# Depthwise convolution and input projection as nine-tap TensorE products

**Profiler page.** One profiled execution on the slowest core, in us unless ns is written; L12 is line 12 of the kernel. 1 busy time (PEld: TensorE's weight loads), 2 busy tenths in 40 slices (PEclk: granted clock), 3 DMA queues, 4 the chain that ended last, 5 costly groups with the idle time before them and its releaser, 6 DMA issues. The chain is left out here.

```text
span 8402.8 us, 167778 instructions
## 1 busy us (share of the span) xinstructions
PE 5892.6 (70%) x64808; PEld 3631.1 (43%) x64808; DVE 7352.0 (87%) x4089; ACT 4455.5 (53%) x6051; POOL 4597.2 (55%) x2228
## 2 busy tenths in 40 slices
PE   5666577777777577777777789976664666666687
PEld 2333355555555455555555545533332333333343
DVE  9999799999999799999999922269996999999855
ACT  5666455555555455555555411135554666666565
POOL 8888688777777488787787600038883000000001
PEclk7555788888888788888888899975556777787788
DMA  2233434334434334444334255522224554555344
GB/s 68 85 92 87 54 51 54 51 50 53 52 52 51 43 50 52 52 53 53 50 52 52 42 152 145 146 74 84 90 84 71 55 56 55 54 56 55 60 115 98
DMA packets 1178643, 577.57 MB, mean 69 GB/s; under 512 B 949260, under 2 KB 1108120, under 8 KB 1175704
## 3 DMA queue, kind: packets, MB, share of 16 engines
q1 hardware_dynamic: 1178008, 568.29, 39.2%
HBM read 355.76 MB, written 212.34 MB: 68 GB/s over the span
## 5 line engine op out<-in xcount | busy, mean ns | idle before, releaser
L770 DVE TENSOR_TENSOR_SCAN col_state<-col_decay,col_drive 128x4704 f32<-128x4704 f32 x192 | 1913.8, 10041 | 64.6 <-ACT col_drive L685 35.8
L770 DVE TENSOR_TENSOR_SCAN row_state<-row_decay,row_drive 128x4704 f32<-128x4704 f32 x192 | 1913.7, 10039 | 62.8 <-ACT row_drive L685 36.8
L554 POOL TENSOR_TENSOR c_diag<-col_c_raw,col_mask 128x96 f32<-128x96 f32 x192 | 1529.2, 7994 | 464.3 <-PE col_p_y L595 352.6
L554 POOL TENSOR_TENSOR c_diag<-row_c_raw,row_mask 128x96 f32<-128x96 f32 x192 | 1497.4, 7829 | 453.5 <-PE row_p_y L595 375.0
L383 DVE SCALAR_TENSOR_TENSOR p_acc<-p_xpad,p_conv_w,p_acc 96x384 f32<-96x384 f32 x1536 | 1320.7, 930 | 0.0
L595 PE MATMUL col_p_y<-col_state,c_diag 128*32 128x96 f32 x18432 | 923.9, 353 | 452.3 <-DVE col_state L770 279.0
L595 PE MATMUL row_p_y<-row_state,c_diag 128*32 128x96 f32 x18432 | 913.3, 353 | 387.0 <-DVE row_state L770 265.5
L680 ACT ACTIVATE col_decay<-col_p_fill,col_neg_a 128x768 f32<-128x768 f32 x576 | 559.5, 971 | 912.8 <-PE col_p_fill L578 658.5
L680 ACT ACTIVATE row_decay<-row_p_fill,row_neg_a 128x768 f32<-128x768 f32 x576 | 559.2, 971 | 836.3 <-PE row_p_fill L578 571.3
L746 DVE TENSOR_TENSOR_SCAN seq_inputs<-seq_decay,seq_inputs 128x1568 f32<-128x1568 f32 x288 | 984.3, 3418 | 3.2
L595 PEld LDWEIGHTS col_p_y<-col_state,c_diag 128*32 128x32 f32 x18432 | 635.1, 131 | 583.3 <-DVE col_state L770 287.3
(11 more groups left out here) (124 smaller groups left out, 9713.3 us busy)
## 6 DMA issues: line engine op xcount, KB each, us to landing
rows<-rec_dram SPq DMA_DIRECT2D x1296, 144.0 KB
rec_dram<-p_rec SPq DMA_DIRECT2D x288, 324.0 KB, 3.2
xact_dram<-p_xact SPq DMA_DIRECT2D x96, 288.0 KB, 3.3
y_dram<-row_y_sb SPq DMA_DIRECT2D x96, 288.0 KB, 2.4
y_dram<-col_y_sb SPq DMA_DIRECT2D x96, 288.0 KB, 2.4
merge_y_in<-y_dram SPq DMA_DIRECT2D x96, 288.0 KB
merge_y_in<-y_dram SPq DMA_DIRECT2D x576, 48.0 KB
b_diag<-rec_dram SPq DMA_DIRECT2D x1152, 9.0 KB
```

Of the source, the lines that this page charges most:

```text
L554: c = pool.tensor_tensor(c_diag[k][:, j::4, j * SEQ:(j + 1) * SEQ], c_raw[k][:, j::4].unsqueeze(2).broadcast_to([128, STEPS // 4, SEQ]), m ...
L770: dve.tensor_tensor_scan(flat(state[d][:])[:, way], flat(decay[h][:])[:, way], flat(drive[h][:])[:, way], 0.0, ALU.mult, ALU.add).then_inc ...
```

**Starting point.**

| what | value |
| --- | --- |
| median of 3 runs | 8407.14 us (8404.56 to 8419.36) |
| profiled execution | 8404.64 us, span 8402.8 us |
| TensorE busy | 5892.6 us (70%) |
| VectorE busy | 7352.0 us (87%) |
| ScalarE busy | 4455.5 us (53%) |
| GpSimd busy | 4597.2 us (55%) |
| first and last scan start, row stage | 904.7 and 2834.4 us |
| first and last scan start, column stage | 2895.2 and 4827.9 us |
| first and last transpose start, merge | 4864.2 and 5515.7 us |
| last record store start, second project stage | 6385.7 us |
| first and last scan start, sequence stage | 6435.1 and 7930.7 us |

**Reference program.**

```python
# first block
x_proj = x_flat @ W_in
x_ssm, x_gate = jnp.split(x_proj, 2, axis=-1)
x_2d = conv_general_dilated(x_2d, conv_w, (1, 1), [(1, 1), (1, 1)], feature_group_count=192) + conv_b
x_2d = silu(x_2d)
def sel(xs):
    return (xs @ W_sB, xs @ W_sC, softplus(xs @ W_sd + b_sd))
...
# a scan step, for each of 16 states
h = exp(dt * A) * h + dt * Bt * xt
y = einsum('bdn,bn->bd', h, Ct)
...
y_merged = concatenate([y1, y2, y3, y4], axis=-1) @ W_merge + b_merge
out = (y_merged * silu(x_gate)) @ W_out
# second block: the same projection and convolution, one scan, layer norm, gate, output and fuse products, a norm over each image, and the residual
```

**Patch.** In both project stages the projection and the convolution become one product: for each of the nine taps a weight matrix w_in * conv_w (96 x 192) is formed once, and TensorE accumulates nine shifted patches of the padded input against them, a row of ones carrying the bias. ScalarE copies three column-shifted variants of the input for it. The result has pixels on partitions; it is transposed once to channels on partitions for the selection products, whose results again have pixels on partitions. Softplus, u and the split into bf16 parts are done on whole chunks (three groups of 128 pixels in one instruction), with the middle part on ScalarE and the last part on VectorE. The input and the intermediate x are kept in padded planes. The scans store y in pixel order, in three transfers per direction and tile, and the merge stage loads it in three transfers per chunk; the pixel order within a chunk is by groups of 16 columns throughout. In the diff, a line "..." marks what is left out, and lines of the old project stage are left out, since they stand above.

```diff
+    BIAS_TAP = 4
     w_in = sb("w_in", [CM, DI])
-    conv_w = sb("conv_w", [HD, 2, TAPS])
-    conv_b = sb("conv_b", [HD, 2])
-    w_sel = sb("w_sel", [HD, 2, 2, 128])
-    dt_b = sb("dt_b", [HD, 2])
+    conv_w = sb("conv_w", [CM, TAPS, DI])
+    w_conv = sb("w_conv", [CM + 1, TAPS, DI])
+    w_sel = sb("w_sel", [HD + 1, 2, DI + NS])
+    w_c = sb("w_c", [HD, 2, NS])
     ident = sb("ident", [128, 128])
     if not first_block:
         w_low = sb("w_low", [RANK, DI])
         w_up = sb("w_up", [RANK, DI])
 
-    xs = sb("xs", [CM, 3, CH])
-    xpad = sb("xpad", [HD, 2, HH + 2, WW + 2])
-    acc = sb("acc", [HD, 2, 2, CH])
-    xact = sb("xact", [HD, 3, 2, CH])
-    mag = sb("mag", [HD, 2, CH])
-    emag = sb("emag", [HD, 2, CH])
-    lmag = sb("lmag", [HD, 2, 2, CH])
-    pos = sb("pos", [HD, 2, 2, CH])
-    dt = sb("dt", [HD, 2, 2, CH])
-    u = sb("u", [HD, 2, 2, CH])
-    bc = sb("bc", [2 * NS, 3, CH])
-    bc_rows = sb("bc_rows", [2 * NS, 3, CH])
+    xp = sb("xp", [CM, 2, (SEQ + 2) * PADDED])
+    x_var = sb("x_var", [CM + 1, 2, 3, SUBS, (SEQ + 2) * 16])
+    x_tm = sb("x_tm", [128, 3, SUBS, DI])
+    x_cm = sb("x_cm", [HD + 1, 3, 2, CH])
+    mag = sb("mag", [128, 2, SUBS, DI])
+    vals = sb("vals", [128, 2, SUBS, REC])
+    rest = sb("rest", [128, SUBS, REC])
     rec = sb("rec", [128, 3, SUBS, RECORD], BF16)
-    rest = sb("rest", [128, SUBS, REC])
+    c_rows = sb("c_rows", [NS, 3, CH])
+    c_cols = sb("c_cols", [NS, 3, CH])
     zero = sb("zero", [128, 1])
 
-    p_in = ps("p_in", [HD, 2, 512])
-    p_sel = ps("p_sel", [128, 2, 512])
-    p_tr = [ps(f"p_tr{i}", [128, 512]) for i in range(SUBS)]
+    p_conv = ps("p_conv", [128, SUBS, 512])
+    p_tr = ps("p_tr", [HD, 2, 512])
+    p_sel = ps("p_sel", [128, SUBS, 512])
+    CT = slice(DI + 2 * NS, DI + 2 * NS + 128)
...
+                if since(g, 2):
+                    sp.wait_ge(x_cut, g - 1)
+                sp.dma_start(xp[:, k % 2, :],
+                             x_pad[b, :, k * SEQ * PADDED:(k * SEQ + SEQ + 2) * PADDED]).then_inc(x_loaded[k % 2], 16)
...
+        pe.wait_ge(w_done, 1)
+
+        def step(s):
+            if at := s.at(3):
+                g, k, b = at
+                pe.wait_ge(x_cm_done, g + 1)
                 if since(g, 1):
+                    pe.wait_ge(dt_done, g)
+                    pe.wait_ge(sel_copied, g)
                 for sub in range(SUBS):
                     cols = slice(sub * 128, sub * 128 + 128)
                     for h in range(2):
+                        rows = HD + 1 - h
+                        pe.matmul(p_sel[:, sub, 0:DI + NS], x_cm[0:rows, k % 3, h, cols], w_sel[0:rows, h, :], start=(h == 0), stop=(h == 1))
+                    for h in range(2):
+                        mm = pe.matmul(p_sel[0:NS, sub, CT], w_c[:, h, :], x_cm[0:HD, k % 3, h, cols], start=(h == 0), stop=(h == 1))
+                mm.then_inc(sel_ready, 1)
+            if at := s.at(2):
+                g, k, b = at
+                pe.wait_ge(silu_done, g + 1)
                 if since(g, 1):
+                    pe.wait_ge(x_cm_done, g)
+                for sub in range(SUBS):
                     for h in range(2):
+                        mm = pe.transpose(p_tr[:, h, sub * 128:sub * 128 + 128], x_tm[:, k % 3, sub, h * HD:(h + 1) * HD], ident[:])
+                mm.then_inc(tr_ready, 1)
+            if at := s.at(1):
+                g, k, b = at
+                pe.wait_ge(x_cut, g + 1)
+                if since(g, 1):
+                    pe.wait_ge(silu_done, g)
+                for sub in range(SUBS):
+                    for tap in range(TAPS):
+                        dy, dx = divmod(tap, 3)
+                        rows = CM + 1 if tap == BIAS_TAP else CM
+                        patch = x_var[0:rows, k % 2, dx, sub, dy * 16:dy * 16 + 128]
+                        mm = pe.matmul(p_conv[:, sub, 0:DI], patch, w_conv[0:rows, tap, :], start=(tap == 0), stop=(tap == TAPS - 1))
+                mm.then_inc(conv_ready, 1)
 
...
+            if at := s.at(3):
+                g, k, b = at
+                act.wait_ge(sel_ready, g + 1)
+                if since(g, 2):
+                    act.wait_ge(dt_done, g - 1)
+                act.activation(mag[:, k % 2], p_sel[:, :, 0:DI], ACT.Abs).then_inc(sp_step, 1)
+                if since(g, 2):
+                    act.wait_ge(lo_done, g - 1)
+                act.activation(vals[:, k % 2, :, 2 * DI:], p_sel[:, :, DI:DI + NS], ACT.Copy)
+                if since(g, 3):
+                    act.wait_ge(c_stored[k % 3], 16 * C_DMAS * (2 * b + k // 3))
+                ct = p_sel[0:NS, :, CT]
+                if first_block:
+                    act.activation(c_cols[:, k % 3, :].rearrange("p (s c r) -> p s c r", s=SUBS, r=SEQ),
+                                   ct.rearrange("p s (r c) -> p s c r", r=SEQ), ACT.Copy)
+                act.activation(c_rows[:, k % 3, :].rearrange("p (r s c) -> p s r c", s=SUBS, r=SEQ),
+                               ct.rearrange("p s (r c) -> p s r c", r=SEQ), ACT.Copy).then_inc(sel_copied, 1)
+            if at := s.at(2):
+                g, k, b = at
+                act.wait_ge(tr_ready, g + 1)
+                if since(g, 3):
+                    act.wait_ge(x_stored[k % 3], 16 * (2 * b + k // 3))
+                    act.wait_ge(sel_ready, g - 2)
+                act.activation(x_cm[0:HD, k % 3], p_tr[:, :, 0:CH], ACT.Copy).then_inc(x_cm_done, 1)
+            if at := s.at(0):
+                g, k, b = at
+                act.wait_ge(x_loaded[k % 2], 16 * (3 * b + k // 2 + 1))
+                if since(g, 2):
+                    act.wait_ge(conv_ready, g - 1)
+                for dx in range(3):
+                    a = act.activation(x_var[0:CM, k % 2, dx].rearrange("c s (r w) -> c s r w", w=16),
+                                       xp[:, k % 2, :].rearrange("c (r w) -> c r w", w=PADDED)[:, :, dx:dx + WW].rearrange("c r (s w) -> c s r w", w=16),
+                                       ACT.Copy)
+                a.then_inc(x_cut, 1)
+            if at := s.at(3):
+                g, k, b = at
+                act.wait_ge(sp_step, 3 * g + 1)
+                act.activation(mag[:, k % 2], mag[:, k % 2], ACT.Exp, scale=-1.0).then_inc(sp_step, 1)
+                act.wait_ge(sp_step, 3 * g + 2)
+                act.activation(mag[:, k % 2], mag[:, k % 2], ACT.Ln, bias=1.0).then_inc(sp_step, 1)
+            if at := s.at(4):
+                g, k, b = at
+                act.wait_ge(u_done, g + 1)
+                if since(g, 3):
+                    act.wait_ge(rec_stored[k % 3], 16 * SUBS * (2 * b + k // 3))
+                act.activation(rec[:, k % 3, :, 0:REC], vals[:, k % 2], ACT.Copy).then_inc(hi_done, 1)
             if at := s.at(1):
                 g, k, b = at
+                act.wait_ge(conv_ready, g + 1)
                 if since(g, 3):
                     act.wait_ge(u_done, g - 2)
+                act.activation(x_tm[:, k % 3], p_conv[:, :, 0:DI], ACT.Silu).then_inc(silu_done, 1)
             if at := s.at(4):
                 g, k, b = at
                 act.preload_act_table_set("natural_log_exp_and_others")
+                act.wait_ge(rest_done, g + 1)
+                act.activation(rec[:, k % 3, :, REC:2 * REC], rest[:], ACT.Copy).then_inc(mid_done, 1)
+            elif at := s.at(1):
+                act.preload_act_table_set("natural_log_exp_and_others")
 
...
+        dve.tensor_tensor(w_conv[0:CM], w_in[:].unsqueeze(1).broadcast_to([CM, TAPS, DI]), conv_w[:], ALU.mult).then_inc(w_done, 1)
+
+        def step(s):
+            if at := s.at(3):
+                g, k, b = at
+                dve.wait_ge(sp_step, 3 * g + 3)
                 if since(g, 2):
+                    dve.wait_ge(hi_done, g - 1)
+                dve.scalar_tensor_tensor(vals[:, k % 2, :, 0:DI], p_sel[:, :, 0:DI], 0.0, mag[:, k % 2], ALU.max, ALU.add).then_inc(dt_done, 1)
+                dve.wait_ge(dt_done, g + 1)
+                dve.wait_ge(sel_copied, g + 1)
+                dve.tensor_tensor(vals[:, k % 2, :, DI:2 * DI], vals[:, k % 2, :, 0:DI], x_tm[:, k % 3], ALU.mult).then_inc(u_done, 1)
+            if at := s.at(4):
+                g, k, b = at
+                dve.wait_ge(hi_done, g + 1)
+                if since(g, 1):
+                    dve.wait_ge(lo_done, g)
+                dve.tensor_tensor(rest[:], vals[:, k % 2], rec[:, k % 3, :, 0:REC], ALU.subtract).then_inc(rest_done, 1)
+            if at := s.at(4):
+                g, k, b = at
+                dve.wait_ge(mid_done, g + 1)
+                dve.tensor_tensor(rec[:, k % 3, :, 2 * REC:3 * REC], rest[:], rec[:, k % 3, :, REC:2 * REC], ALU.subtract).then_inc(lo_done, 1)
 
...
+            if at := s.at(5):
+                g, k, b = at
+                pool.wait_ge(lo_done, g + 1)
+                for q, n_q, p in B_COPIES:
+                    lo = PARTS * REC + q * NS
+                    for sub in range(SUBS):
```

(112 more changed lines are left out.)

195 lines of the change are left out of this document (56 added, 139 removed).

**After the run.** The kernel now needs 4.1% less time.

The changed kernel takes 8059.72 us (median of 4 runs, 8055.7 to 8068.42), against 8405.85 us of the kernel before beside it: a ratio of 0.9589, 95% interval 0.9572 to 0.9605. The forecast was 8,015 us, range 7,880 to 8,190.

A forecast was written before the change was run, and what follows sets the result against it. VectorE was taken to bound the two project stages, with TensorE the bound after the change. From 8,407 us, 335 (project stages), 40 (merge) and 15 (last stage) were taken off: about 8,015 us, range 7,880 to 8,190.

The forecast's parts named there:

- The step that names the old bound: Project stages: VectorE is the bound, busy 723 of 780 us and 749 of 760, mostly with eighteen tap operations a chunk.
- A chunk on TensorE: Project stages after the change: convolution 8.9 us, selection products 3.4, transposes 0.7; 13.0 us, 13.6 with hand-overs, above ScalarE's 10.8.
- The clock: Project stages: TensorE becomes the bound, stays dense and should keep the high clock, 0.97 in the merge stage against 0.56.
- The strongest way to the other side: Short TensorE-ScalarE waits keep the clock low: a chunk costs 26 us, the whole about 9,250 us; slower was given 0.10.
- The saving in the project stages: Two project stages: chunks go from about 17.3 to 13.6-14 us; 96 chunks save about 96 x 3.5 = 335 us.
- The merge stage: TensorE idles 51 us in 630 behind the last of eighteen loads; eight remain, giving back some 40 us.
- The last stage and the scans: The last stage may give 15 us; the scans, bound by VectorE, should not move, their smaller-cut stores off the path.

**Why the prediction was right, and where its terms were off.**

The kernel became 346 us faster, ratio 0.9589 (0.9572 to 0.9605); 8,015 us was forecast and 8,060 measured. The outcome and the new bound were forecast rightly, the reason for the old bound only by half. That the total came within 45 us is in part luck: some 60 us too much in the project stages was set against some 31 us too little in the merge stage.

**The main cause.** In the two project stages VectorE was the bound, and what made it so was GpSimd working beside it. Sixteen taps took 8.55 us where GpSimd made no progress and 14.23 us where it did; a chunk took 16.95 us, and VectorE had no idle time in it. Every tap that lasted 1.2 to 2.2 us had started while GpSimd was at its splitting, sum or product, and every tap of some 0.6 us while it was not (241 and 400 taps of the first stage). The change takes the taps off VectorE, and a chunk takes TensorE's 13.72 us. But with all taps left on VectorE, GpSimd's sum, product and splitting moved to VectorE and ScalarE, and the record store issued one chunk later, a chunk took 13.75 us and the kernel 8116.6 us against 8405.6 of before beside it (ratio 0.9659). So it is the parting of the two engines that these stages gained by: the change made them 275 us shorter (145.2 + 129.3), the other way 289 us (149.4 + 139.9). TensorE's convolution is one of two ways to it, and in these stages no better than the other. Nor does it need the rest: with the convolution on TensorE and the splitting put back on GpSimd (the sum and the product stayed on VectorE) the kernel took 8063.0 us, as the change does. That the other way still ended at 8,117 and not 8,060 us comes from the merge stage, which it left as it was (651.1 us against 580.0). What the later store does alone was not run.

The Trainium skill, SBUF — State Buffer, section "Who interferes with whom", says that a VectorE instruction with two SBUF inputs contends with a GpSimd instruction that reads SBUF, that the port pair they share is an exclusive lock, and that issue order decides which of them blocks. The traces agree that the two hold each other up: one tap lasted 0.614 us in the median and up to 2.153 us before, and never more than 0.616 us in the kernel that had freed VectorE of GpSimd's work. They do not bear out the order everywhere: one GpSimd sum lasted 13.21 us, while 22 operations of VectorE that began after it went ahead of it; in the steady part such a sum took 2.15 us, and 1.81 us beside an idle VectorE.

**The step that names the old bound: half right.** The prediction said that VectorE was the bound through its eighteen tap operations a chunk. The busy share was right. It took VectorE's busy time as the taps' own work and did not see that GpSimd's company made two fifths of it (14.23 against 8.55 us).

**A chunk on TensorE: right in its sum.** It was put at 8.9 us for the convolution, 3.4 for the selection products and 0.7 for the transposes, 13.6 us with hand-overs; measured 13.72. The convolution took 8.8 us (from 400.25 to 409.04 us in the trace); the selection products took about 4.2 us (to 413.27 us), 0.8 us more than forecast. The 0.6 us allowed for hand-overs, of which TensorE showed none, nearly covered that, so two sizes were off against each other. ScalarE, put at 10.8 us, waited 3.3 us in each chunk of 13.72 and so worked about 10.5.

**The clock: right.** A dense TensorE was expected to keep the high rate, as in the merge stage. The granted clock was 1.00 in both project stages, at 0.56 before, with TensorE busy 560 of 560 us. The strongest way to the other side, a chunk of 26 us at the low clock, did not come. With two of the nine taps left out, a chunk fell to 11.76 us, just the twelve instructions' 1.95 us less, still at 1.00.

**The saving in the project stages: too large, 335 us forecast and 275 measured.** Two sizes were off. A chunk before took 16.95 us, not the 17.3 us of the prediction, so a chunk saves 3.23 us and not 3.5. And the first few chunks of a stage were cheap before: there the tap groups follow each other in 9.1 us, as GpSimd has no work yet, twice in the first project stage and three times in the second. Ninety-six times 3.23 us would be 310; five steps of 9.1 us in place of 16.95 make 39 us, which is about what is missing (35).

**The merge stage: too small, 40 us forecast and 71.5 measured.** The prediction counted TensorE's idle time of 51 us behind the loads. The trace shows the queue that issues the transfers as the bound: twenty transfers a chunk, 14.16 us without a pause, after seven chunks of 12.3 to 13.0 us. With nine, a chunk takes TensorE's 12.3 us, at a clock of 1.00 where it had been 0.97 with the gaps. The idle time of 51 us went whole; the clock may have given the other 20 (an estimate: 3% of the stage's 600 us of TensorE work is 18 us). With the three y loads cut into fourteen by columns, the queue ran without a pause again, a chunk took 15.05 us and the kernel 8182.2 us. That run made the pieces smaller as well as more, so the number of transfers and the size of their pieces are not parted. (There were nineteen loads a chunk, not eighteen as the prediction has it.)

**The last stage and the scans: small.** 15 us were forecast for the last stage, and 9.9 came between the two profiled executions (444.4 and 434.5 us). That this is the change's doing is not shown: in two kernels that left the last stage as it was before, with only GpSimd's project work moved, it took 433.3 and 433.4 us. The scans were to stay; the three scan stretches together took 8.7 us more. One of those two kernels, whose scans were untouched too, took 9.4 us more in them, so nothing of this can be put down to the change.

**What to carry to other kernels.**

When an engine is full, compare the length of one of its instructions where the other engines are quiet (a stage's first chunks are a good place) with the steady part: if they differ, the bound may be the company and not the work, and moving the neighbour may be worth as much as moving the work. A queue that issues transfers in order is an engine too: add up its issue times per chunk, and look at what stands behind a store in it, as a load behind a late store can close a ring that no engine's busy time shows. When a load is cut into pieces, cut it so that every piece still spans the long outer dimension.

**What was not expected of the hardware.**

- Fourteen transfers of one or two rows of 16 pixels moved at 49 GB/s and took 18.47 us of the issuing queue; fourteen with the same bytes in all, cut by columns of y, took 11.04 us.
- GpSimd can be held off for long: one sum of 768 columns took 13.21 us beside back-to-back taps on VectorE, 2.15 us in the steady part and 1.81 us beside an idle VectorE.
- With GpSimd's work moved but the order of the queue kept, the taps fell to 8.55 us and the kernel still became slower (8456.4 us, ratio 1.0063), through a ring of 18.31 us in which a load stood behind a store.
